# Raw expert weights in six buffers, rows asked for two blocks sooner, and four reorderings around them

**Profile.** How to read it: one execution, slowest core, us unless ns; L and a number is a source line. 1 busy time by engine, 2 the same in 40 slices (tenths; PEclk the granted TensorE clock), 3 DMA queues, 4 the chain that set the end, 5 groups by cost and what they waited for, 6 DMA issues and landing times.

```text
span 426.3 us, 5291 instructions; the slowest of 8 cores (417.7 to 426.3 us)
## 1 busy us (share of the span) xinstructions
PE 314.1 (74%) x1686; PEld 265.9 (62%) x1686; DVE 294.6 (69%) x642; ACT 227.6 (53%) x408; POOL 159.2 (37%) x316
## 2 busy tenths in 40 slices
PE   4400005799999866978858962898598789999996
PEld 2100005378887755756648842697498789999995
DVE  0899998757598956787832869343658865856663
ACT  2799993546446454464457475532058465435520
POOL 4477760427002133433205566803056310422400
PEclk9955556589899998989885596599859898899999
DMA  5999600445795997999214370619830055462001
GB/s 136 320 322 272 206 1 0 149 148 146 257 297 171 308 330 265 310 296 315 91 50 121 100 297 0 216 38 208 185 57 2 2 199 245 149 212 85 2 0 49
DMA packets 18651, 69.93 MB, mean 164 GB/s; under 512 B 3914, under 2 KB 4362, under 8 KB 14730
## 3 DMA queue, kind: packets, MB, share of 16 engines
q1 hardware_dynamic: 15984, 52.07, 39.4%
q0 software_dynamic: 2640, 17.53, 12.7%
HBM read 54.35 MB, written 10.49 MB: 152 GB/s over the span
## 4 chain that ended last, share of the span: by engine, by line
PE 53%; DVE 20%; DMA 8%; issue 6%; ACT 5%; SPq 5%; POOL 2%; ACTq 0%; POOLq 0%; DVEq 0%
PE bank L644 17%; PE bank L674 8%; DVE gr_junk L565 8%; SPq L1738 4%; DMA bl_kept<-rows_by_expert 4%; PE bank L1012 4%; PE bank L965 3%; PE bank L1867 3%; DVE unit_lo L276 3%; PE bank L1961 3%; DMA unit_raw<-in_moe_w,ro_weights_at 3%; PE bank L1946 2%; PE bank L1399 2%; PE bank L1380 2%; PE bank L435 1%
## 5 line engine op out<-in xcount | busy, mean ns | idle before, releaser
L276 DVE TENSOR_TENSOR unit_lo<-unit_raw,unit_hi 128x1024 fp32r<-128x1024 f32 x65 | 87.5, 1378 | 18.7 <-ACT unit_hi L267 13.9
L267 ACT ACTIVATE unit_hi<-unit_raw 128x1024 fp32r<-128x1024 f32 x50 | 50.0, 1050 | 19.6 <-DMA unit_raw<-in_moe_w,ro_weights_at 11.3
L1031 POOL CAST unit_hi<-unit_raw 128x1024 fp32r<-128x1024 f32 x13 | 18.5, 1425 | 76.6 <-PE bank L1012 76.6
L276 POOL TENSOR_TENSOR unit_lo<-unit_raw,unit_hi 128x1024 fp32r<-128x1024 f32 x10 | 24.7, 2471 | 59.4 <-ACT unit_hi L267 59.4
L449 PE MATMUL bank<-ident,gr_sim 128*128 128x128 f32 x32 | 6.3, 390 | 47.4 <-DVE gr_sim L587 47.4
L644 PE MATMUL bank<-ml_xT_hi,unit_hi 128*128 128x256 f32 x128 | 37.2, 290 | 0.0
L644 PE MATMUL bank<-ml_xT_lo,unit_hi 128*128 128x256 f32 x128 | 36.8, 288 | 0.0
L644 PE MATMUL bank<-ml_xT_hi,unit_lo 128*128 128x256 f32 x128 | 36.8, 288 | 0.0
L478 ACT ACTIVATE gr_junk<-gr_sim,gr_mid 128x512 bf16<-128x512 f32 x48 | 34.7, 723 | 4.0 <-POOL gr_mid L520 1.2
L449 PEld LDWEIGHTS bank<-ident,gr_sim 128*128 128x128 f32 x32 | 6.2, 302 | 47.6 <-issue 47.6
L1012 PE MATMUL bank<-unit_hi,bl_hT_hi 128*128 128x512 f32 x30 | 15.6, 520 | 15.9 <-DVE bl_hT_lo L999 15.9
(11 more groups left out here) (339 smaller groups left out, 1008.2 us busy)
## 6 DMA issues: line engine op xcount, KB each, us to landing
unit_raw<-in_moe_w SPq DMA_DIRECT2D x10, 1536.0 KB, 10.1
unit_raw<-in_mlp_w SPq DMA_DIRECT2D x8, 1536.0 KB, 7.7
rows_by_expert<-bl_kept SPq DMA_DIRECT2D x1, 3840.0 KB, 27.4
bl_kept<-rows_by_expert SPq DMA_DIRECT2D x15, 256.0 KB, 9.2
outputs_by_expert<-bl_out SPq DMA_DIRECT2D x15, 256.0 KB, 3.8
at_K<-h_hi SPq DMA_DIRECT2D x8, 256.0 KB, 4.5
unit_hi<-in_values POOLq DMA_DIRECT2D x1, 1056.0 KB, 6.7
unit_lo<-in_values POOLq DMA_DIRECT2D x1, 1056.0 KB, 8.5
```

The costliest lines, as they stand in the source:

```text
L267: act.activation(g["w_hi"][buffer_of(u)][:, part], raw[:, part], ACT.Copy).then_inc(ready, 1)
L276: return eng.tensor_tensor(g["w_lo"][buffer_of(u)][:, part], g["raw"][raw_of(u)][:, part], g["w_hi"][buffer_of(u)][:, part].bitcast(F32), ...
L1031: pool.tensor_copy(self.g["w_hi"][buffer_of(u)][:, DOWN], self.g["raw"][raw_of(u)][:, DOWN]).then_inc(self.g["d_h"], 1)
```

**Timings so far.**

| what | before |
|---|---|
| time, median of 3 runs (lowest, highest) | 424.66 us (422.68, 426.28) |
| the profiled execution's own time, and the span on its slowest core | 428.05 us, 426.3 us |
| TensorE busy, VectorE, ScalarE, GpSimd (share of the span) | 74%, 69%, 53%, 37% |
| the 15 blocks, from the first block product to the last (122.8 to 224.9 us) | 102.1 us, TensorE busy 81.0 us |
| attention weights folded, outputs brought back (224.9 to 239.7 us) | 14.8 us |
| kv stage (239.7 to 266.0 us) | 26.3 us |
| a unit's weights by the sync engine, 1536 KB, median from issue to landing | 10.1 us |
| a unit's weights gathered for an extra block, median | 11.4 us |
| a block's rows, 256 KB, median | 9.2 us |
| Wq, Wk, Wo, Wv, issued one after the other in the graph stage, to landing | 28.9, 21.1, 18.9, 19.1 us |

**Reference program.**

```python
x = x + tanh(g_xattn[0]) * L0_xattn(ctx, layernorm(x))      # graph stage: top-k mask, no weights of the units
x = x + tanh(g_ffn[0])   * L0_ffn(layernorm(x))             # mixture of experts: the change acts here
x = x + tanh(g_xattn[1]) * L1_xattn(layernorm(x), ctx)      # kv stage
x = x + tanh(g_ffn[1])   * L1_ffn(layernorm(x))             # attention, then a gated MLP of 8 units

def L0_ffn(x):                                              # 8 experts, 2 for each token, hidden width 256
    probs = softmax(x @ router_w); topk_w, topk_idx = top_k(probs, 2); topk_w /= sum(topk_w)
    y = (silu(x @ w_gate[e]) * (x @ w_up[e])) @ w_down[e]   # for the chosen experts e, weighted and added
    shared = (silu(x @ sw_gate) * (x @ sw_up)) @ sw_down    # width 512: two units of 256
    return routed + shared

def L1_xattn(p, k_v):
    kv = k_v @ W_k.T + b_k
    sim = (p @ kv) @ kv.T * 512 ** -0.5                     # then a layer norm over the row, gamma, beta
    return softmax(norm(sim) * ln_gamma + ln_beta)
```

**Patch.**

- Blocks use six raw buffers, 3 and 4 among them, and the extra blocks four. Units 2 and 3 are fetched in the graph stage, in the place of Wq, Wk, Wo and Wv.
- Those four are fetched one by one during the last blocks instead.
- Rows of a block are asked for two blocks sooner, units of the sync engine's queue two sooner, gathers two sooner for the first four extra blocks and one sooner for the last three.
- ScalarE does the query weights' first two pieces ahead of the eviction of the block's output, not behind it.
- VectorE does query piece 2 ahead of the copies for the folded weights, and piece 3 ahead of the last tile's additions.
- In the kv stage the fourth score tile goes to bank 0, and ScalarE copies the second half of the value weights after the second exponential, not before the first square.

```diff
-BLOCK_RAWS = (0, 5, 1, 2)
+BLOCK_RAWS = (0, 1, 3, 4, 2, 5, 0, 1, 3, 4, 2, 5, 0, 1, 2, 5, 0)
+EXTRA_RAWS = (0, 1, 2, 5)
+SIM_BANKS = (4, 5, 6, 0)
...
-    return u if u < 3 else BLOCK_RAWS[(u - 3) % len(BLOCK_RAWS)]
+    return BLOCK_RAWS[u]
...
         unit_load(sp, g, 1)
         g["blocks"].clear(sp)
-        att.load(sp, i)
+        unit_load(sp, g, 2)
+        unit_load(sp, g, 3)
+        att.load_small(sp, i)
...
         sp.wait_ge(g["graph_x"], T)
-        unit_load(sp, g, 2)
-        unit_load(sp, g, 3)
-        unit_load(sp, g, 5)
+        unit_load(sp, g, 4)
+        unit_load(sp, g, 6)
         for b in range(STAGED):
             blocks.stage(sp, b)
         units.u_ps.wait(sp, 2 * units.groups)
-        unit_load(sp, g, 4)
+        unit_load(sp, g, 5)
+        unit_load(sp, g, 7)
+        blocks.stage(sp, STAGED)
+        blocks.stage(sp, STAGED + 1)
         for b in range(BLOCKS):
-            u = b + 6
+            u = b + 8
             if u < SHARED + E_:
                 unit_load(sp, g, u)
-            if b + STAGED < BLOCKS:
-                blocks.stage(sp, b + STAGED)
+            if b >= BLOCKS - STAGED - 1 and b < BLOCKS - 1:
+                slot_done(sp, g, 4)
+                att.load(sp, g["i"], b - (BLOCKS - STAGED - 1))
+            if b + STAGED + 2 < BLOCKS:
+                blocks.stage(sp, b + STAGED + 2)
             blocks.store(sp, b)
...
         for b in range(BLOCKS - 2):
-            if is_extra(b + 6):
-                blocks.load_extra(pool, b + 6)
+            for u in range(SHARED + E_, MLP_FIRST):
+                if b == u - (8 if u < SHARED + E_ + len(EXTRA_RAWS) else 7):
+                    blocks.load_extra(pool, u)
             blocks.split_down(pool, b + 4)
...
-            blocks.out_ready(act, b)
             if b in (BLOCKS - 3, BLOCKS - 2):
                 slot_done(act, g, 2)
                 blocks.turned.wait(act, BLOCKS)
                 att.query_weights_hi(act, b - (BLOCKS - 3))
+            blocks.out_ready(act, b)
...
+        att.query_weights_lo(dve, 2)
         att.wo_a_by_heads(dve, bank[:, 4, 0:P])
-        att.query_weights_lo(dve, 2)
...
         for t in range(T):
+            if t == T - 1:
+                att.query_weights_lo(dve, 3)
             weighted(t)
...
-        att.query_weights_lo(dve, 3)
...
-            at_least(pe, att.wu_c, t - 1)
-            pe.matmul(bank[:, 4 + t, :], outT[:, t, :], kvT[:], start=True, stop=True).then_inc(sim_p, 1)
+            if t == 2:
+                pe.wait_ge(att.wu_c, 1)
+            pe.matmul(bank[:, SIM_BANKS[t], :], outT[:, t, :], kvT[:], start=True, stop=True).then_inc(sim_p, 1)
...
         features(1)
-        att.value_weights_hi(act, 1, bank[:, 6:8, :])
         square(0)
...
         square(3)
-        for t in range(1, T):
+        exponential(1)
+        att.value_weights_hi(act, 1, bank[:, 6:8, :])
+        for t in range(2, T):
             exponential(t)
...
     def tensor(pe):
+        pe.wait_ge(g["kv_scaled"], T)
         for t in range(T):
```

More of the change, by code:

```diff
@@ L167, in build_program @@
             raw_in=[sem(f"unit_raw{p}_arrived") for p in range(RAWS)],
-            extra_in={p: sem(f"unit_raw{p}_gathered") for p in BLOCK_RAWS},
+            extra_in={p: sem(f"unit_raw{p}_gathered") for p in EXTRA_RAWS},
             gate_h=sem("unit_gate_hi_ready"), gate_l=sem("unit_gate_lo_ready"),
@@ L1345, in __init__, with load, load_small @@
         self.wu_p, self.wu_c, self.wu_l = sem("at_wu_done"), sem("at_wu_copied"), sem("at_wu_lo_ready")
[L1347 to L1350, removed]
+    def load(self, sp, i, k):
+        name, s = (("WqT", self.q_in), ("WkT", self.q_in), ("Wo", self.v_in), ("Wv", self.v_in))[k]
+        sp.dma_start(self.raw[:, k, :].rearrange("p (c o) -> p c o", c=DC),
+                     i[name].rearrange("(c p) o -> p c o", p=P)).then_inc(s, 16)
+    def load_small(self, sp, i):
         sp.dma_start(self.A[:], i["A"].rearrange("(c p) r -> p c r", p=P)).then_inc(self.small_in, 16)
@@ L1501, in square @@
             act.wait_ge(sim_p, t + 1)
-            act.activation(yb[:, t, :], bank[:, 4 + t, :], ACT.Square, scale=KV_SCALE, accum_out=sv[:, t:t + 1])\
+            act.activation(yb[:, t, :], bank[:, SIM_BANKS[t], :], ACT.Square, scale=KV_SCALE, accum_out=sv[:, t:t + 1])\
                .then_inc(sv_r, 1)
@@ L1566, in scaled @@
             dve.wait_ge(srs_r, t + 1)
-            dve.scalar_tensor_tensor(y[:, t, :], bank[:, 4 + t, :], sr[:, own], gamma[:], ALU.mult, ALU.mult).then_inc(y_r, 1)
+            dve.scalar_tensor_tensor(y[:, t, :], bank[:, SIM_BANKS[t], :], sr[:, own], gamma[:], ALU.mult, ALU.mult)\
+               .then_inc(y_r, 1)
         def maximum(t):
```

**Outcome.** Change in run time: -1.2%.

The changed kernel took 421.48 us (median of 22 runs), the kernel before 425.50 us beside it. The ratio is 0.9879, 95% interval 0.9856 to 0.9903: faster by 1.2%, about 5.1 us, where 12 us were forecast. The ratios leave out the slow executions that the program has now and then, and as the profiled execution of the kernel before was one of them (granted clock 0.806 to 0.818 on cores 0 to 3, 0.826 to 0.837 on cores 4 to 7), gains are taken from the ratios, and from profiles only how they came about.

A forecast was written before the change was run, and what follows sets the result against it. Transfers were taken to bound the blocks' second stretch, by lateness and by bytes; 8.8 + 2.5 + 1.5 = 12.8 us, of which 12 were taken, gave 412.5 us, with 405 to 420.5 us in 8 of 10 cases.

The forecast's parts named there:

- the transfers' worth: Blocks' second stretch: asking sooner and moving two units (3.1 MB) into the graph stage saves 8.8 us.
- two bounds: Blocks' second stretch: bytes at 301 GB/s, about 36 us; TensorE's 33.67 us at the first stretch's density, 37.4 us.
- The sum: Whole kernel: 8.8 us from transfers plus 2.5 and 1.5 us from reorderings, 12.8 us in all.
- The caution in the prediction: Whole kernel: of the summed 12.8 us only 12 were taken, since the DMA engines stay nearly full.
- The one by bytes: Blocks' second stretch: its 13.9 MB without 3.1 MB need about 36 us at 301 GB/s.
- The first term: Last block: query pieces ahead of the evictions take 2.5 us of ScalarE from between eviction and next hidden copy.
- The second: Kv stage: four overlapping value copies of 0.47 us leave the path to the first square, saving 1.5 us.
- the folding keeps its length: Tail: the folding products were said to keep their length, as were attention and the MLP.
- The other side: Tail: four attention weights again take 18.9 to 28.9 us to land, losing up to 19 us; time 431 us.

**Why the prediction was wrong.**

The forecast was 412.5 us (405 to 420.5), measured were 421.48 us. The direction was right, and at the middle also that it would be more than 1%; the size was not: 5.1 us instead of 12.

**The main cause.** Most of what the transfers won was lost in a new wait: ScalarE waits for the store of a block's output. What is asked for sooner, the gathered weights above all, fills the DMA engines (0.94 busy at 322 GB/s on the slowest core), the longest 256 KB store of a core then lands 12 to 20 us after its issue (the median is about 4), and the kernel has two output buffers, which cover about two blocks of 5.5 us. ScalarE stood 4 to 11 us per core (mean 8.1, before 0.6), and TensorE with it. With four output buffers and otherwise only the load of Wv held back behind their last stores the kernel took 413.96 us, ratio 0.9707: 7.3 us of the 426.26 us of the kernel before come back, and no core waits for a store. Long stores were there before, 10 to 15 us on each core at the longest, but there a block took up to 9.8 us in the same part, and two buffers nearly covered them.

**The step that failed** is the one that put the transfers' worth at 8.8 us: it took the later part of the blocks (157.6 to 203.8 us of the kernel before) down from 46.2 to 37.4 us by two bounds, bytes over GB/s and TensorE's work at the density of the earlier part, and had no term for the store. With the reorderings undone the transfers gave 2.5 us, not 8.8. The sum counted those transfers that were late before (rows, gathered weights), and those now arrive earlier; the store shares the DMA engines with them, and had only 0.6 us of waits before. The caution in the prediction, 0.8 us off because the DMA engines stay nearly full, looked at the right resource and priced it nine times too low. With four buffers the transfers are worth 0.9707 / 0.9939, or about 9.9 us, if the parts multiply as they did with two; that is near 8.8, and with it the whole gain is 12.5 us, near the forecast. Part of this agreement is chance, as the transfers' term was too low and the reorderings' too high, and the bounds are not shown to be right. The one by bytes took 3.1 MB off for two units that this part had not carried: of its 13.91 MB 10.14 MB were on GpSimd's queue, the gathers, and 3.74 MB on the sync engine's, nearly all rows and stores, as the last unit there had been asked for at 145.46 us, 12 us ahead of it. And the six blocks of that part became only 5.2 us shorter (mean over the cores, from 40.3 us with the reorderings alone to 35.1 us with the transfers and four buffers added); the rest of the 9.9 us lies elsewhere, and no run takes it apart.

**The reorderings** were put at 2.5 + 1.5 = 4.0 us; alone they gave 0.9939, about 2.6 us. The first term held nearly: with the query piece ahead of the eviction TensorE's wait ahead of the last block's down product fell from 3.65 to 1.60 us on every core, and the block took 3.5 us instead of 5.5. The second did not: the stretch from the kv stage's first turn to the attention's first projection got 0.4 us shorter with the reorderings alone (mean over the cores, 30.0 to 29.6 us) and 0.6 us in the change (29.4 us), not 1.5. The value copies left the path, but on the slowest core ScalarE then waited 1.1 us for TensorE's first score tile. The prediction said that the folding keeps its length, and nearly it did, by two effects that it did not look at and that cancel. The copies for the second folding product now come behind query piece 2, which cannot start before the last outputs are stored, and TensorE waits 3.7 to 4.1 us there (with the reorderings alone) instead of 1.1. But the first folding product took 3.3 us on a core where it had taken 6.5 us, as on six of the eight cores of the kernel before: the granted clock was 1.00 in it instead of 0.50, behind the shorter wait. Putting query piece 2 back behind the copies, in the changed kernel, brought the wait from 4.0 to 1.1 us on the slowest core; its worth in time, 1.5 us at the middle, is within the measurement's uncertainty.

**The other side**, four attention weights that land as late as in the graph stage (18.9 to 28.9 us) and cost up to 19 us, did not come: over all cores they landed in 5.9 to 14.7 us. ScalarE waited up to 2.2 us for Wk, and on the three cores that had lost least to the stores TensorE waited 2.0 to 3.4 us for Wv.

**The slowest of eight.** The mean of the cores' spans in the changed kernel's profile is 413.4 us, the slowest 419.5; one core ran in 405.8 us, with 4.1 us of waits for stores, and the two slowest waited 10.5 and 11.2 us. Which core ends last changes from one execution to the next, and the metric takes the worst of them. The kernel before had such a spread too, 7.4 to 14.6 us between its cores, so it is not the stores' alone; with four buffers it is 3.8 to 6.7 us, and the blocks' stretch, 84.8 to 99.2 us in the change, is 87.0 to 90.4 us.

**What to carry to other kernels.**

When transfers are asked for sooner, list the ones that were not, above all stores. Compare their landing with the time that their buffers cover, at the DMA share to be expected afterwards, not at the one of the old profile. The median landing says little: it was 4.4 us here while the longest, 18.9 us, set the pace; look at the longest and at the wait behind it. And where a change in order takes work off one engine's path, ask which engine waits for what now comes second.

**What the runs showed of the hardware.**

A 256 KB store that landed in 2.02 us while the DMA engines were 0.33 busy took 18.95 us while they were 0.99 busy, on the same core of the changed kernel. Bytes on another engine's queue counted: in the 23 us around that store GpSimd's queue moved 5.62 of 7.41 MB, and with four gathers on it asked for one block later the waits for stores fell from a mean of 8.1 to 5.2 us per core. From 145 to 168 us, with the DMA engines 0.92 to 1.00 busy, each of the eight cores moved 296 to 323 GB/s in the changed kernel and 319 to 328 GB/s with four output buffers. The Trainium skill's page "DMA: Bandwidth & Descriptors", section "Specifications", puts the limit of a core's share of HBM at about 358 GB/s; these full stretches of 23 us stayed 8 to 17% below it.

TensorE's granted clock in the first folding product was 0.50 (1.2 GHz) on a core where the engine had waited 3.65 us ahead of the product before it, and the 32 products took 6.5 us; it was 1.00 (2.4 GHz) where that wait was 1.60 us, and they took 3.3 us. The longer wait did not always bring the lower clock: with the transfers alone, where it was 3.65 us on all eight cores, the first folding product took 6.4 to 6.5 us on five of them and 3.4 to 3.6 us on three (granted clock 0.92 on one of these).
